# Two staging buffers for the transposed weight tiles, and their store issued from another queue

## What was changed

`twb` and `tsg` get two buffers each, used in turn; the waits for them reach back two tiles in place of one; and the store of the transposed tile is issued on SP's stream in place of POOL's. The order of the emitted work and the sizes stay as they are.

```diff
-    twb = sb("twb_sb", [128, D], BF16, 200960)
-    tsg = sb("tsg_sb", [128, 8, 128], BF16, 203008)
+    twb = [sb(f"twb{i}_sb", [128, D], BF16, [200960, 205184][i]) for i in range(2)]
+    tsg = [sb(f"tsg{i}_sb", [128, 8, 128], BF16, [203008, 207232][i]) for i in range(2)]
...
-        evw = P.op("V", E_ts(twb, tstg[par], scale_col, None, ALU.mult),
-                   waits=[E.get(("ttr", k - 1))], inc="v")
+        kp = k % 2
+        evw = P.op("V", E_ts(twb[kp], tstg[par], scale_col, None, ALU.mult),
+                   waits=[E.get(("ttr", k - 2))], inc="v")
         tfree[par] = evw
         evt = QS.issue((lambda d_, s_: lambda e: e.dma_start_transpose(d_, s_))(
-            tsg, twb), waits=[evw, E.get(("twr", k - 1))])
+            tsg[kp], twb[kp]), waits=[evw, E.get(("twr", k - 2))])
         E[("ttr", k)] = evt
-        E[("twr", k)] = QG.issue(dma(dst_ap, tsg), waits=[evt])
+        E[("twr", k)] = QY.issue(dma(dst_ap, tsg[kp]), waits=[evt])
```

## The computation

```python
Q = X @ W_Q; K = X @ W_K; V = X @ W_V
A = einsum('btc,bsc->bts', Q, K) * D          # D[n,m] = 0.99**(n-m) for n >= m, else 0
out = swapaxes(A @ V, -2, -1).reshape(B, T, C)
x = layernorm(x + out)

def _bitlinear(x, w_latent):
    scale = clip(mean(abs(w_latent), axis=1, keepdims=True), 1e-05, None)
    tern = clip(round(w_latent / scale), -1.0, 1.0)
    w = w_latent + stop_gradient(tern - w_latent)
    return x @ (w * scale).T

h = _bitlinear(x, w_fc) + gate * (x @ v.T @ fast_b.T @ u.T)
x = layernorm(x + _bitlinear(relu(h) ** 2, w_proj))
```

## Baseline

| what | us |
|---|---|
| time, median of 2 runs (3476.95 and 3683.89) | 3580.42 |
| the profiled execution's own time | 3473.6 |
| its span (slowest of 8 cores; they span 3463.2 to 3472.0) | 3472.0 |
| PE busy | 2361.1 (68%) |
| DVE busy | 1528.9 (44%) |
| ACT busy | 599.0 (17%) |
| POOL busy | 128.0 (4%) |
| idle of PE ahead of the Q matmuls, of it ended by ACT's copy of Q | 777.9, 704.1 |
| load of a `tstg` tile, median from issue to landing | 4.7 to 4.8 |
| store of a `tsg` tile, median from issue to landing | 3.4 |
| one reduction of a tile on DVE (128 x 1024, 64 of them) | 1.22 |

### Its profile

One profiled execution on the slowest core, in us unless ns is written; L12 is line 12 of the kernel. 1 busy time (PEld: TensorE's weight loads), 2 busy tenths in 40 slices (PEclk: granted clock), 3 DMA queues, 4 the chain that ended last, 5 costly groups with the idle time before them and its releaser, 6 DMA issues.

```text
span 3472.0 us, 35662 instructions; the slowest of 8 cores (3463.2 to 3472.0 us)
## 1 busy us (share of the span) xinstructions
PE 2361.1 (68%) x12264; PEld 1174.4 (34%) x12264; DVE 1528.9 (44%) x1928; ACT 599.0 (17%) x1249; POOL 128.0 (4%) x187
## 2 busy tenths in 40 slices
PE   1788888818264371826537814888888888888887
PEld 0333333303122130312213303444444444444444
DVE  3544445434345352434425103555555555544453
ACT  0222222202011120201102201111111111111111
POOL 0000000000100000010000000000000000000000
PEclk9899999969587785958778967999999999999999
DMA  6221112223322322232131162111111111111110
GB/s 103 43 40 40 37 37 67 61 67 67 79 52 64 73 61 70 64 79 52 40 73 25 31 197 67 37 37 37 37 37 37 40 38 37 42 41 37 37 37 19
DMA packets 164818, 185.55 MB, mean 53 GB/s; under 512 B 107280, under 2 KB 133008, under 8 KB 164368
## 3 DMA queue, kind: packets, MB, share of 16 engines
q0 software_dynamic: 39952, 89.34, 12.1%
q1 hardware_dynamic: 23312, 68.75, 5.6%
q10 hardware_dynamic: 101376, 25.18, 3.9%
HBM read 138.35 MB, written 41.94 MB: 52 GB/s over the span
## 4 chain that ended last, share of the span: by engine, by line
PE 60%; DVE 18%; DMA 13%; issue 5%; another core or an unknown queue 2%; ACT 1%; ACTq 1%; DVEq 1%; POOL 0%; POOLq 0%; SPq 0%
PE pb L140 60%; DMA tsg_sb<-twb_sb 4%; DMA tstg<-wfc 4%; DVE cols_sb L165 3%; DMA tstg<-wpj 3%; DVE t1b_sb L147 2%; DVE outf L143 2%; DVE tstg L143 2%; DVE h L143 2%; DVE h L147 1%; DVE twb_sb L147 1%; DMA xbf<-xfm 1%; DVE tcols_sb L165 1%; DVE tstg L147 1%
## 5 line engine op out<-in xcount | busy, mean ns | idle before, releaser
L140 PE MATMUL pb<-xq_sb,wq_sb 128*128 128x512 bf16 x1024 | 259.1, 417 | 777.9 <-ACT qt_sb L155 704.1
L140 PE MATMUL pb<-h1f_sb,w1t_sb 128*128 128x256 bf16 x4096 | 564.0, 283 | 11.5 <-ACT lr_sb L158 11.5
L140 PE MATMUL pb<-w2t_sb,r_sb 128*128 128x512 bf16 x2048 | 479.7, 398 | 86.5 <-DVE outf L143 65.5
L143 DVE TENSOR_TENSOR r_sb<-rtmp_sb 128x256 bf16<-128x256 f32 x512 | 217.8, 425 | 460.3 <-ACT rtmp_sb L158 460.3
L140 PEld LDWEIGHTS pb<-xq_sb,wq_sb 128*128 128x128 bf16 x1024 | 106.9, 106 | 927.2 <-issue 829.6
L140 PEld LDWEIGHTS pb<-h1f_sb,w1t_sb 128*128 128x128 bf16 x4096 | 369.8, 100 | 124.5 <-issue 22.3
L140 PEld LDWEIGHTS pb<-w2t_sb,r_sb 128*128 128x128 bf16 x2048 | 206.0, 102 | 355.4 <-issue 139.9
L158 ACT ACTIVATE rtmp_sb<-pb 128x256 f32<-128x256 f32 x512 | 196.6, 384 | 455.8 <-PE pb L140 455.8
L165 DVE TENSOR_REDUCE tcols_sb<-tstg 128x8 f32<-128x1024 f32 x64 | 78.1, 1220 | 445.6 <-DMA tstg<-wfc 329.7
L155 ACT CAST qt_sb<-pb 128x512 bf16<-128x512 f32 x128 | 75.0, 586 | 881.5 <-issue 734.8
L140 PE MATMUL pb<-wk_sb,xk_sb 128*128 128x512 bf16 x1024 | 223.6, 379 | 0.0
(11 more groups left out here) (61 smaller groups left out, 2015.9 us busy)
## 6 DMA issues: line engine op xcount, KB each, us to landing
tstg<-wpj POOLq DMA_DIRECT2D x64, 512.0 KB, 4.7
xbf<-xfm POOLq DMA_DIRECT2D x16, 1024.0 KB, 13.1
tstg<-wfc POOLq DMA_DIRECT2D x32, 512.0 KB, 4.8
wt_scr<-tsg_sb POOLq DMA_DIRECT2D x64, 256.0 KB, 3.4
h<-xres SPq DMA_DIRECT2D x32, 512.0 KB, 5.7
out<-outf SPq DMA_DIRECT2D x32, 512.0 KB, 2.8
oat_scr<-oat SPq DMA_DIRECT2D x16, 512.0 KB, 2.9
att<-oat_scr SPq DMA_DIRECT2D x16, 512.0 KB, 4.4
```

What stands on the lines that cost most here:

```text
L140: return _tag(lambda e: e.matmul(out, l, r, start=st, stop=sp), [out], [l, r])
L143: return _tag(lambda e: e.tensor_tensor(out, a, b2, op), [out], [a, b2])
```

## Expected

PE, out of PSUM banks, waits for ACT's copy of Q behind the chunk's transposes. Savings of 414, 89 and about 13 us sum to 516; 3474 less that leaves 2958, plus a little for overlap: 2965 us, range 2930 to 3050.

## Timing with the edit

Change in run time: -14.3%.

The change made the kernel faster: the ratio of the time after to the time before is 0.8568, 95% interval 0.8555 to 0.8581. The profiled execution took 2977.06 us after, 3473.6 before; the spans are 2975.5 and 3472.0 us. The plain medians, 2982.54 us of 11 runs against 3530.10 of 10, also hold runs in which the cores of a die ran disturbed; the ratio leaves those out.

The account below looks back on a forecast made before the run.

Parts of the forecast that it names:

- The main cause: POOL's stream: the next load stands behind the store, 13.9 us per w_proj tile; freed, loads run beside quantization and transposes.
- a small allowance for overlapping transfers: Whole kernel: a little time added to the 2958 us sum for transfers that now overlap, giving 2965 us.
- Chunks with w_fc tiles only: Ends of 7 chunks with a successor: PE restarts near 618.9 in place of 631.6, 12.7 us each, 89 in all.
- The barrier: Last chunk, ahead of the barrier: about 13 us less.
- Chunks with w_proj tiles: Ends of 8 chunks: PE goes on near 1184.5 in place of 1236.3, 51.8 us less each, 414 in all.
- transposes follow at 3.1 us, until DVE sets the pace: End of a w_proj chunk: first transpose at 1159.8, two w_fc tiles at 6.9 us each, last transpose issued near 1182.4.
- Phase 2: The kernel's second phase: its time was to stay as it was.
- The other side: Transposes overlapping loads and stores stretch from 3 us to 14 or more, keeping the old pace: about 3550 us; slower 0.01.

## Looking back

### Why the prediction was right

**The main cause.** The prediction took the cost to be the load of the next tile standing behind the store of the last one in POOL's in-order stream. That is shown. The store moved to SP alone, with single buffers, took the kernel from 3476 to 3065.9 us (ratio 0.8824); the second buffers alone, with the store left on POOL, gave 3481.6 us (1.0015). With the store left on POOL but placed behind the next two loads, the six transposes that hold ACT at the end of a chunk took 29.5 us in place of 75.7, and the fastest execution 3005.5 us; why it stays 23 to 33 us above the kernel after is not fully explained. So what counts is that no load waits in line behind a store which itself waits for a transpose. Freed of that, loads and quantization run beside the transposes, ACT reaches its copy of Q earlier, and PE, which waits for a PSUM bank, idles 302 us in all ahead of the Q matmuls in place of 778.

**The buffers.** The second buffers pay only once the order is mended: from 0.8824 to 0.8568 of the time before, some 89 us (0.0256 of 3476). With one `tsg` each transpose waited for the store of the one before, a step of 6.6 us on average; with two it is 4.9. The prediction did not part the two halves of the change; it counted both at once.

**The sum.** Predicted 516 us less and a small allowance for overlapping transfers, hence 2965 us; the profiled execution lost 496.5 us.

- Chunks with w_fc tiles only: 12.7 us each was predicted. The first six restarts of PE together gained 74.6 us (76 by that price), the one behind chunk 14 gained 12.3. Two tiles are ready when ACT gets free, and PE's idle fell from about 15.5 to 3.0 us; only in chunk 0 was the second tile not ready, and the idle fell from 20.1 to 10.7. Right but for that chunk.
- The barrier: about 13 predicted, 12.8 measured. Right.
- Chunks with w_proj tiles: 51.8 us each predicted, 49.3 measured (394.3 over 8). This term was mis-sized, by 20 us in all; the few us added for overlapping transfers were too few. The step was "transposes follow at 3.1 us, until DVE sets the pace", with the last of them issued 22.6 us behind the first. DVE does set the pace in the end, but later: on average over all cores it is done with the last tile 24.1 us behind the first transpose, and the last transpose is issued at 24.5. The landings had grown, for the transpose's median went from 3.1 us before to 4.8 after in these chunks, and the load of a w_fc tile from 4.7 to 5.5. That holds up DVE: in chunk 9 the third tile's last operation waited 2.11 us for the first transpose to land and free its buffer, and the first w_fc tile's reduction 1.49 us for its load. ACT itself waited for landings with the tile ready for only 0.4 us more. A run with two transposes allowed in flight (0.8504 of the time before) agrees: it took out ACT's wait for the landing before, DVE set the pace in all 64 gaps, and PE's restart came only 1 us earlier, 25.7 us behind the first transpose, where the prediction had 24.7 (1159.8 to 1184.5).
- Phase 2 was to stay; it lost 2.6 us of 1434.

**The other side.** The stated danger was that transposes stretch to 14 us or more when loads and stores run beside them. The direction was right: they stretched, with the share of the DMA engines that is busy at the end of chunk 9 up from 0.29 to 0.73. The size was about a sixth of the feared 11 us: 1.7 us at the median. The Trainium skill, "DMA: Bandwidth & Descriptors", section "Issuing engines are not separate DMA queues", says that transfers from any issuing engine run on the same 16 DMA engines and interleave, and that a second issuer saves only sequencer time. The traces agree on the first half: the landings grew once the transfers overlapped. On the second, the saving here was far more than the 0.9 us of an issue, since what a second stream took away was a blocking wait in front of the loads.

### What to carry to other kernels

Before counting buffers, write down for every in-order stream what stands in front of each load: a store that waits for the end of a chain blocks the start of the next chain, and more buffers behind it give nothing (1.0015 here). Put the store on another stream, or behind the loads of the tiles ahead; then double the buffers, which pays only after that. When transfers that ran one by one begin to overlap, price each at more than it took alone (4.8 us in place of 3.1 here), and follow the longer landings into every engine that waits for them: here they held up DVE more than ACT. Before crediting the wait on the chain of one chunk with the whole gap, look how close the next engine is behind it, in all chunks and cores: here it was 0.4 us on average.

### What was not expected of the hardware

- The store of a transposed tile, 256 KB, landed in 2.56 us from the start of its issue on SP when the stream of tiles was serial, against a median of 3.4 from POOL before, where the issuing instruction alone takes 0.91 us in place of 0.36. In the kernel after it took 4.5 at the median in the chunks with w_proj tiles, 1.8 times the 2.56 from the same SP, with more transfers in flight beside it. With two transposes allowed in flight it took 3.0 at the median in these chunks, though as much was moved beside it; why, no run shows.
- Letting two transposes of ACT's stream fly at once did not shorten a landing by much (median 4.5 us against 4.8 in the chunks with w_proj tiles), and still gave some 0.7% of the time (0.8504 against 0.8568). Nearly half of it, some 10 us, came from chunks with two transposes only, where the second one's issue no longer waited for the first to land.
